# Window attention behind a group norm: pixels centred as they are split, values from fp32r passes, reciprocals by log and exp

**Profile.** The page is one execution under the profiler, slowest core; times in us unless marked ns, Lnnn a source line. Parts: engine busy times, 40 slices in busy tenths (PEclk is TensorE's granted clock), DMA queues, the critical chain, the costliest instruction groups (busy, mean ns, idle before and its releaser), DMA issues. The chain is left out here.

```text
span 641.1 us, 42151 instructions; the slowest of 8 cores (639.0 to 641.1 us)
## 1 busy us (share of the span) xinstructions
PE 569.9 (89%) x19201; PEld 523.9 (82%) x19201; DVE 576.0 (90%) x524; ACT 459.5 (72%) x643; POOL 537.3 (84%) x277
## 2 busy tenths in 40 slices
PE   0863177899999999999999999999999999999997
PEld 0563146899999999999999999999999999999985
DVE  2877874899999999999999999999999999999986
ACT  0001005888888888888888888888888888888883
POOL 9002003899999999999999999999999999999993
PEclk9976677999999999999999999999999999999999
DMA  8999920001333333333333333311111111000013
GB/s 236 330 324 322 326 90 1 1 1 50 100 101 100 100 101 101 100 101 101 100 100 101 101 100 101 100 51 51 51 50 50 51 50 50 37 39 38 38 75 128
DMA packets 13276, 64.85 MB, mean 101 GB/s; under 512 B 1472, under 2 KB 3392, under 8 KB 13248
## 3 DMA queue, kind: packets, MB, share of 16 engines
q1 hardware_dynamic: 13248, 64.56, 31.2%
HBM read 38.86 MB, written 25.69 MB: 101 GB/s over the span
## 5 line engine op out<-in xcount | busy, mean ns | idle before, releaser
L317 POOL TENSOR_TENSOR att<-expd,rden 128x1568 f32<-128x1568 f32 x63 | 223.0, 3540 | 0.0
L735 DVE RECIPROCAL rden<-den 128x392 f32<-128x392 f32 x64 | 166.6, 2603 | 12.1 <-POOL den L310 5.5
L283 POOL TENSOR_TENSOR xn_low<-pixels,xn_high 128x784 fp32r<-128x784 f32 x64 | 119.0, 1860 | 42.5 <-ACT xn_high L343 42.5
L303 POOL TENSOR_TENSOR half<-expd 128x784 f32<-128x784 f32 x64 | 120.9, 1889 | 8.9 <-ACT expd L410 8.7
L529 PE MATMUL ps_scores<-queries,keys 32*64 32x49 f32 x8448 | 103.7, 232 | 22.7 <-issue 10.8
L720 DVE TENSOR_REDUCE smax<-ps_scores 128x392 f32<-128x1568 f32 x64 | 113.8, 1778 | 10.8 <-PE ps_scores L529 10.8
L529 PEld LDWEIGHTS ps_scores<-queries,keys 32*64 32x64 f32 x8448 | 96.9, 133 | 31.1 <-issue 31.1
L727 DVE TENSOR_TENSOR expd<-smax,ps_scores 128x1568 f32<-128x1568 f32 x64 | 114.4, 1787 | 2.2
L539 PEld LDWEIGHTS ps_out<-att,values 49*32 49x32 f32 x7936 | 78.6, 105 | 23.9 <-issue 23.9
L410 ACT ACTIVATE expd<-expd 128x1568 f32<-128x1568 f32 x64 | 96.2, 1503 | 0.8 <-DVE expd L727 0.8
L539 PE MATMUL ps_out<-att,values 49*32 49x49 f32 x7936 | 85.6, 213 | 5.8 <-issue 4.3
(11 more groups left out here) (81 smaller groups left out, 975.0 us busy)
## 6 DMA issues: line engine op xcount, KB each, us to landing
pixels<-x SPq DMA_DIRECT2D x47, 784.0 KB, 19.5
out<-pixels SPq DMA_DIRECT2D x30, 784.0 KB, 5.0
out<-pixels SPq DMA_DIRECT2D x8, 196.0 KB, 2.1
pixels<-x SPq DMA_DIRECT2D x4, 196.0 KB, 21.2
w_qkv<-w_qkv_t SPq DMA_DIRECT2D x1, 192.0 KB, 8.7
w_proj<-w_proj_t SPq DMA_DIRECT2D x1, 64.0 KB, 8.7
group<-group_mean SPq DMA_DIRECT2D x1, 64.0 KB, 8.9
```

Of the source, the lines that this page charges most:

```text
L283: pool.tensor_tensor(xn_low[:, u % RING, :], unit_pixels(u), plain(xn_high[:, u % RING, :]), ALU.subtract).then_inc(s_low, 1)
L303: pool.tensor_tensor(half[:, :, :], a[:, 0:2, :], a[:, 2:4, :], ALU.add).then_inc(s_half, 1)
L317: pool.tensor_tensor(att[:, u % RING, :, :], expd[:, u % EXPS, :, :], rden[:, u % 2, :].unsqueeze(1).broadcast_to([P, NH, PN]), ALU.mult). ...
L735: dve.reciprocal(rden[:, u % 2, :], den[:, u % 2, :]).then_inc(s_r, 1)
```

**Starting point.**

| | before |
|---|---|
| median of 3 runs | 641.83 us (641.17 to 642.42) |
| profiled execution: span of its slowest core | 641.1 us |
| spans of the 8 cores | 639.0 to 641.1 us |
| VectorE busy, share of the span | 576.0 us, 90% |
| TensorE busy (matmuls) | 569.9 us, 89% |
| GpSimd busy | 537.3 us, 84% |
| ScalarE busy | 459.5 us, 72% |
| VectorE busy in 160 to 400 us | 230.83 of 240 us |
| TensorE busy in 160 to 400 us | 235.23 of 240 us |
| GpSimd busy in 160 to 400 us | 237.72 of 240 us |
| ScalarE busy in 160 to 400 us | 207.07 of 240 us |
| GpSimd low part of the pixels, one unit | 1.86 us |
| VectorE reciprocal, one unit | 2.60 us |
| VectorE low part of the attended (784 elements), one unit | 0.91 us |

**Task.**

```python
def conv(x, w_qkv, w_proj):            # x: (8, 128, 224, 224), float32
    xw = x.reshape(B, C, nWh, 7, nWw, 7).transpose(0, 2, 4, 1, 3, 5).reshape(Bwin, C, 7, 7)
    qkv = einsum('bcxy,oc->boxy', xw, w_qkv).reshape(Bwin, 3*C, 49).transpose(0, 2, 1)
    q, k, v = split(qkv, 3, axis=2)                       # 4 heads of 32 channels
    scores = einsum('bnhd,bmhd->bnmh', q, k) * 32 ** -0.5
    attn = softmax(scores, axis=-1)                       # over the last axis: the 4 heads
    out = einsum('bnmh,bmhd->bnhd', attn, v)              # back to (B, C, H, W)
    return einsum('bchw,oc->bohw', out, w_proj)

def gn(v):                                                # 32 groups of 4 channels
    return (v - mean) / sqrt(var + 1e-5)                  # over the group's channels and all pixels

y = x + conv(gn(x), w_qkv, w_proj)
```

**Modification.** The pixels are centred (minus the group mean) while they are split: ScalarE writes the high part with a bias, VectorE the low part. The parts now lie in 64-wide slots of one window each, the weights of all of queries, keys and values are scaled and split, and there is no bias. The values come from three fp32r passes over these parts, 128 columns each. The denominator's reciprocal moves from VectorE to ScalarE, as Ln and then Exp with scale -1, under one table set. Keys, queries and scores read 49 columns of each window; the matmuls of keys and queries run over 50 columns a window (400 in all). The order of stages changes on every engine, and the special path of the last four units goes.

```diff
-            def low_part(u):
-                pool.wait_ge(s_xh, u + 1)
-                pool.tensor_tensor(xn_low[:, u % RING, :], unit_pixels(u), plain(xn_high[:, u % RING, :]),
-                                   ALU.subtract).then_inc(s_low, 1)
...
-            steps([(sum_halves, -2), (sum_heads, -2), (next_low_part, 1), (normalise_attention, -3)])
...
+            steps([(normalise_attention, -1), (sum_halves, 0), (sum_heads, 0)])
...
-                act.wait_ge(s_k_ps, 2 * (LEAD + u - RING + 1))
-                act.activation(xn_high[:, u % RING, :], unit_pixels(u), ACT.Copy).then_inc(s_xh, 1)
+                act.wait_ge(s_v_ps, 2 * (LEAD + u - RING + 1))
+                act.activation(xn_high[:, u % RING, :, 0:N], by_window(unit_pixels(u)), ACT.Identity,
+                               bias=minus_mean[:, :]).then_inc(s_xh, 1)
...
-            def normalise(u):
-                loaded(u)
-
-                act.wait_ge(s_v_ps, 2 * (LEAD + u - RING + 1))
-                act.activation(unit_tokens(u), by_window(unit_pixels(u)), ACT.Identity,
-                               scale=coef[:, 0:1], bias=coef[:, 1:2]).then_inc(s_xn, 1)
...
-                act.activation(queries[:, u % RING, o * TOK:(o + 1) * TOK], ps[:, 0:TOK],
-                               ACT.Identity, bias=bias[:, 0:1]).then_inc(copied, 1)
+                act.activation(by_window(queries[:, u % RING, o * TOK:(o + 1) * TOK]),
+                               windows_in(ps)[:, :, 0:N], ACT.Copy).then_inc(copied, 1)
...
+            def log_of_denominator(u):
+                act.wait_ge(s_den, u + 1)
+                act.activation(rden[:, u % 2, :], den[:, u % 2, :], ACT.Ln).then_inc(s_ln, 1)
+
+            def reciprocal(u):
+                act.wait_ge(s_ln, u + 1)
+                act.activation(rden[:, u % 2, :], rden[:, u % 2, :], ACT.Exp,
+                               scale=-1.0).then_inc(s_r, 1)
...
-            steps([(copy_first_k, 0), (copy_first_q, 0), (copy_second_q, 0), (copy_second_k, 0),
-                   (normalise, -2), (copy_attended, -4), (next_high_part, 2), (exp, -1),
-                   (copy_first_v, -2), (copy_second_v, -2)], NUNIT - 1)
...
+            steps([(reciprocal, -4), (copy_first_v, -3), (copy_second_v, -3), (copy_attended, -5),
+                   (copy_first_k, -1), (copy_first_q, -1), (exp, -3), (copy_second_q, -1),
+                   (copy_second_k, -1), (next_high_part, 0), (log_of_denominator, -3)])
...
-                high = xn_high[:, u % RING, o * TOK:(o + 1) * TOK]
-                low = xn_low[:, u % RING, o * TOK:(o + 1) * TOK]
...
+                high = xn_high[:, u % RING, o * OCT:(o + 1) * OCT, 0:EVEN]
+                low = xn_low[:, u % RING, o * OCT:(o + 1) * OCT, 0:EVEN]
...
             def project_v(u, o, ps):
+                w_high = w_parts[:, 0, 2 * C:3 * C]
+                w_low = w_parts[:, 1, 2 * C:3 * C]
                 for a in range(PAIRS // 2):
                     w = o * OCT + 2 * a
-                    mm = pe.matmul(ps[:, a * C:(a + 1) * C],
-                                   xn[:, u % 2, w:w + 2, :].rearrange("p j n -> p (j n)"),
-                                   w_qkv[:, 2 * C:3 * C], start=True, stop=True)
-                return mm
+                    to = ps[:, a * C:(a + 1) * C]
+                    pe.matmul(to, two_windows(xn_low, u, w), w_high, start=True, stop=False)
+                    pe.matmul(to, two_windows(xn_high, u, w), w_high, start=False, stop=False)
+                    mm = pe.matmul(to, two_windows(xn_high, u, w), w_low, start=False, stop=True)
+                mm.then_inc(s_v_ps, 1)
...
-                            mm = pe.matmul(ps_s[j * HALF:(j + 1) * HALF, h, a * N:(a + 1) * N],
-                                           keys[rows, u % RING, t:t + HALF],
+                            mm = pe.matmul(ps_s[j * HALF:j * HALF + N, h, a * N:(a + 1) * N],
+                                           keys[rows, u % RING, t:t + N],
...
-                first_k(t)
-                first_q(t)
-                with pe.If(turn >= ATTEND_FROM):
-                    project_second(t - 5)
-                second_q(t)
-                second_k(t)
-                with pe.If(turn >= ATTEND_FROM):
-                    attend(t - 4)
-                scores(t)
-                with pe.If(turn >= VALUES_FROM):
-                    first_v(t - 2)
-                    second_v(t - 2)
-                    project_first(t - 4)
...
+                with pe.If(turn < TURNS):
+                    first_k(1)
+                    first_q(1)
+                    second_q(1)
+                    second_k(1)
+                with pe.If(turn >= 2):
+                    project_first(1 - PROJECT_BEHIND)
+                    project_second(1 - PROJECT_BEHIND)
+                with pe.If(turn < TURNS):
+                    banks_read(s_q_copied[1])
+                    first_v(1 - VALUES_BEHIND)
+                    banks_read(s_k_copied[1])
+                    second_v(1 - VALUES_BEHIND)
+                with pe.If(turn >= 1):
+                    attend(1 - ATTEND_BEHIND)
+                with pe.If(turn < TURNS):
+                    scores(1)
...
+            def low_part(u):
+                dve.wait_ge(s_xh, u + 1)
+                dve.scalar_tensor_tensor(xn_low[:, u % RING, :, 0:N], by_window(unit_pixels(u)),
+                                         minus_mean[:, :], plain(xn_high[:, u % RING, :, 0:N]),
+                                         ALU.add, ALU.subtract).then_inc(s_low, 1)
...
-            def reciprocal(u):
-
-                dve.wait_ge(s_den, u + 1)
-                dve.reciprocal(rden[:, u % 2, :], den[:, u % 2, :]).then_inc(s_r, 1)
...
-            steps([(add_first_residual, -5), (add_second_residual, -5), (reciprocal, -2),
-                   (low_of_attended, -4), (max_of_heads, 0), (subtract_max, 0)])
...
+            steps([(add_first_residual, -5), (add_second_residual, -5), (subtract_max, -2),
+                   (next_low_part, 0), (low_of_attended, -4), (max_of_heads, -1)])
```

More of the change, by code:

```diff
@@ L48, in window_attention_groupnorm_kernel @@
     LATE_STEPS = 4
[L49 to L51 removed]
+    BETWEEN, VAR, DEV, GROUP_STEPS = 2, 3, 4, 5
+    PADS = 12
     LEAD = 2
[L57 to L59 removed]
+    TURNS = NUNIT // 2
+    ZERO_TURN = 2
+    VALUES_BEHIND, ATTEND_BEHIND, PROJECT_BEHIND = 1, 3, 4
     ctx = ExitStack()
@@ L93, in window_attention_groupnorm_kernel @@
         minus_half = sb("minus_half", [P, 1])
-        coef = sb("coef", [P, 2])
+        coef = sb("coef", [P, 1])
         pixels = sb("pixels", [P, SLOTS, STRIP])
[L97 to L103, removed]
+        xn_high = sb("xn_high", [P, RING, UNIT, HALF], FP32R)
+        xn_low = sb("xn_low", [P, RING, UNIT, HALF], FP32R)
+        keys = sb("keys", [P, RING, UTOK])
+        queries = sb("queries", [P, RING, UTOK])
         values = sb("values", [P, RING, PAIRS, C])
@@ L197, in loads_before, with steps @@
             return (2 if s < SLOTS else 3) - (s % SLOTS == counted[-1])
[L201 to L207, removed]
+        def steps(stages):
             offsets = [offset for _, offset in stages]
-            for t in range(-max(offsets), end):
+            for t in range(-max(offsets), NUNIT - min(offsets)):
                 for stage, offset in stages:
@@ L237, in _ @@
             sp.wait_ge(s_bn, STRIPS).then_inc(s_warm, 1)
[L238 to L243, removed]
+            for s in range(STRIPS - 1):
+                sp.wait_ge(s_o_ps, LEAD + (s + 1) * UPS + 1)
                 sp.dma_start(out[:, s * STRIP:(s + 1) * STRIP],
@@ L249, in _ @@
                     load(s - 1 + SLOTS)
[L250 to L257, removed]
+            for g in range((STRIPS - 1) * PIECES, STRIPS * PIECES):
+                if g < 2 * (NUNIT - 1):
+                    sp.wait_ge(s_o_ps, LEAD + NUNIT)
+                else:
+                    sp.wait_ge(s_done, g - 2 * (NUNIT - 1) + 1)
+                sp.dma_start(out[:, g * TOK:(g + 1) * TOK],
+                             octet_pixels(g)).then_inc(s_st[SLOTS - 1], 16)
+            for slot in range(SLOTS - 1):
+                sp.wait_ge(s_st[slot], 32)
+            sp.wait_ge(s_st[SLOTS - 1], 16 * (1 + PIECES))
         @block.gpsimd
         def _(pool):
-            pool.memset(xn[:, :, :, :], 0.0).then_inc(s_pad, 1)
-            pool.memset(plain(xn_high[:, :, :]), 0.0).then_inc(s_pad, 1)
-            pool.memset(plain(xn_low[:, :, :]), 0.0).then_inc(s_pad, 1)
+            pool.memset(plain(xn_high[:, :, :, :]), 0.0).then_inc(s_pad, 1)
+            pool.memset(plain(xn_low[:, :, :, :]), 0.0).then_inc(s_pad, 1)
             pool.memset(keys[:, :, :], 0.0).then_inc(s_pad, 1)
@@ L279, in _ @@
                                ALU.subtract).then_inc(s_pl, 1)
-            def low_part(u):
-                pool.wait_ge(s_xh, u + 1)
-                pool.tensor_tensor(xn_low[:, u % RING, :], unit_pixels(u), plain(xn_high[:, u % RING, :]),
```

(146 more changed lines are left out.)

167 lines of the change are left out of this document (53 added, 114 removed).

**Effect.** Slower: a run takes 21.8% more time than it did.

| | before | changed |
|---|---|---|
| median | 641.87 us (4 runs, 641.17 to 642.42) | 783.12 us (4 runs, 781.21 to 784.61) |
| ratio | | 1.218 (95% interval 1.212 to 1.225) |
| profiled span, slowest core | 641.1 us | 780.9 us |

The change makes the kernel 141 us slower. The page of the changed kernel: first the span and the busy time of each engine, with its share; then three of the costliest groups, in the columns of the earlier trace rows.

The account below looks back on a forecast made before the run. It took the steady stretch of about 60 units as the bound: 7.0 us through ScalarE plus 2.9 us of values, given as 9.8 us a unit, 1.5 us more, times 60 is 90 us; predicted 730 us, range 665 to 775.

Parts of the forecast that it names:

- largest term: TensorE's values: 24 instructions instead of 16, each with a fresh 128-column load, 24 x 0.12 = 2.9 us a unit.
- a cycle through ScalarE: ScalarE's passes from one unit's values' end until the next values may start: about 7.0 us; TensorE's own work needs 6.3.
- the two ends: The kernel's ramp and tail, taken to roughly cancel, so nothing was added to the 90 us.
- the 1.1 us of the forecast: Extra TensorE time a unit for the values, 2.9 us against 1.8 us before.
- Both other prices that the forecast named: Value matmuls at 0.07 us, loads hidden (values 1.7 us, kernel 619 us), or 0.23 us (5.5 us, nearly 890 us).
- this late copy: Ahead of the values: the first values wait for a copy that ScalarE makes behind the 1.5 us exp.
- the first keys' copy: On TensorE: nothing stands between first and second queries any more, so it waits for the key copy; no separate size.
- Ramp and tail roughly cancel.: Start and end of the kernel: changes there were taken to offset each other, adding nothing to the 90 us.
- ScalarE's busy time: ScalarE loses a normalisation and gains two passes over 392 elements; its total stays near 7.5 us a unit.
- The relief of VectorE and GpSimd: VectorE loses the 2.6 us reciprocal and gains about 0.9 us; GpSimd loses the low part, 1.86 us.

**Why the prediction was wrong.**

The forecast was slower, 730 us in a range of 665 to 775; the kernel took 783.1 us. Direction and largest term were right. The time fell outside the range because two steps failed: the waits of the new order were taken for a cycle through ScalarE and set too low, and the two ends were put at nothing. The sum was also added up low: its 7.0 and 2.9 us are 9.9 us a unit and not 9.8, which would have made about 739 us, still inside the range.

**The values.** The forecast had 24 matmuls of 128 columns, each bound by its weight load at 0.12 us, 2.9 us a unit. They issue 0.112 us apart and take 2.8 us from first start to the attend group, so this term held. That the load is what binds is an estimate from rows: at the rate of the 392-column passes, 0.18 us each, 128 columns would pass in 0.06 us. The Trainium skill (TensorE: Matmul & The Clock Gate, "LDWEIGHTS (loading the stationary operand)") gives the loading time as columns / 1.2 ns, 107 ns for 128 columns. The distance of 0.112 us between starts is close to that; the record of one such load holds 193 ns, and that of one of 32 columns 107 ns where the formula has 27. The passes are the largest single cause of the slowdown: with them alone, in the old order, the kernel took 691.5 us, 49 us more than before; with plain fp32 values in the new order it took 726.5 us, 57 us less than with the passes. A unit loses 0.8 us by them, less than the 1.1 us of the forecast. In the old order the values took 0.94 us more (2.73 against 1.79) and the steps behind them gave some 0.15 us back; in the new order plain fp32 values would have taken 1.97 us and not 1.8. Both other prices that the forecast named (0.07 us and 0.23 us a matmul) are ruled out by the 0.112 us.

**The waits, the step that failed.** The forecast added ScalarE's passes from the end of one unit's values to the copies ahead of the next values, got 7.0 us, and took that as the cycle. Measured are 7.47 us outside the values, and ScalarE's chain from one unit's values to the next is not what sets them; only its short stretch behind a unit's own keys tells, in the first point below. With the reciprocal back on VectorE, 1.0 us less a unit on ScalarE, the kernel took 789.5 us, the steady pace did not move by more than 0.01 us (10.28 us a unit) and ScalarE waited more for TensorE. That 7.0 came out near 7.47 is luck. Against the kernel before, TensorE lost 1.0 us a unit outside the values where the forecast had 0.7, and most of it in its own sequencer:

- 0.57 us once in two units ahead of the values of the even unit (TensorE's loop takes two units a turn, the even one first). A wait for a copy that ScalarE makes behind the 1.5 us exp ended when the last of the six queued projection matmuls had just started, and two branches came after it. With the even unit's values under one branch, and none behind the wait, the kernel took 758.9 us, and with the exp moved behind the copies, all branches kept, 762.1 us: 24 and 21 us less than 783.1 us. The forecast had named this late copy but priced it as a mere wait and not as what it does to the branches behind it.
- 0.57 us of idle time once in two units where the loop turns (the step of the scores is 2.00 us there and 1.53 us in the other unit). In the changed order 128 short score matmuls stand ahead of the turn, in the old order three projections of 0.18 us each. The trace shows the hole in all kernels with the new order and not in the old one. That the place of the turn is its cause was argued and not tried.
- about 0.27 us a unit for the first keys' copy, which the forecast had named. With a projection moved into it, on top of the single branch, the stall went and a longer one came, 770.7 us against 758.9 us.
- about 0.14 us more from the attend group to the scores, and 0.1 us for 400 columns instead of 392 in twelve matmuls. These are read from the trace only, and so is the size of the keys' stall. The smaller score loads gave back about 0.1 us (1.43 against 1.54 us for the group).

The Trainium skill (Advanced Engine Details and Errata, "Control Flow Timing") has a compare-and-branch at about 108 ns. By this the two further branches ahead of the even values would be an estimated 0.2 us; the hole that vanished with them was 0.57 us, so the measurement decides, and what makes up the rest was not found.

**"Ramp and tail roughly cancel."** They cost 13 us more than before: 9 us in the first units, 5 us at the end, 1 us gained ahead. In 115 to 135 us the granted clock was 0.52 against 1.00, close to its lower level of 1.2 GHz, after TensorE had been busy for 7.4 of 10 us with its waits in the fill. The kernel before had been busy for 7.0 of the same 10 us and stayed at 1.00, so why the clock fell here stays open. The last units run short groups with 2 to 3 us of waiting between them, at a granted clock of 0.64 from 753 us on, where the old special path of the last four units stayed at 1.00. How much of the 9 and 5 us is clock and how much is waiting was not separated.

**The sum.** Forecast: 1.5 us x 60 units = 90 us. Measured: 2.01 us x 63 = 127 us (63 steps between 64 units), and 13 us at the ends. ScalarE's busy time, which the forecast left near 7.5 us a unit, was 7.2 us before and 6.8 us after (459.5 and 436.8 us over 64 units); nothing in the sum hangs on it. The main cause of the measured outcome is thus twofold: the value passes, some 50 to 57 us of the 141, and the new order's waits and branches on an engine that had no slack, of which 0.3 us a unit (about 20 us) is shown by two independent runs and the rest, some 50 us in the steady part, is read from steps and holes in the trace. That rest is in the steps outside the values, since 84 us of the slowdown stayed in the run with plain fp32 values; which of them costs what was not tried one by one. The relief of VectorE and GpSimd could not pay, because TensorE worked without a pause before and is on the path for every microsecond that it is given.

**What to carry to other kernels.**

Where several engines are near full, moving work off all but one of them pays nothing if that one gains work: take the pace from the stream of the engine that never pauses, instruction by instruction, and price matmuls with a short moving side by what their weight load leaves between two starts (0.112 us here for 128 columns, where the length alone would give 0.06). Price an order by where its waits end: in this kernel a wait that ended late held the sequencer, and the branches behind it, free elsewhere, became a hole. A hole of that kind is closed from either side, by earlier data or by fewer branches, and a stage moved into a stall needs its own inputs checked first.

**What was not expected of the hardware.**

- A plain fp32 matmul of 128 columns costs two instructions about 0.12 us apart, an fp32r one of 128 columns one of 0.112 us: at this width an fp32r pass costs a little under half of the full fp32 matmul, so three of them are 1.4 to 1.5 times as dear (2.82 against 1.97 us in the new order, 2.73 against 1.79 us in the old one). At 392 columns a pass takes 0.18 us.
- Three branches between the two octets of values cost nothing in the changed kernel (the 0.11 us step goes on across them, with 12 matmuls queued), while two branches behind a late wait cost over half a microsecond. On the same stream a branch was worth nothing or, behind such a wait, up to 0.3 us (0.57 us for the two).
- ScalarE copies 128x392 from PSUM in 0.50 us as a plain copy and took 0.59 us with the bias before the change; the hole after every 49 elements of the source, new with the change, did not make it dearer. The Ln and the Exp of 128x392 took 0.51 and 0.53 us, so the pair costs 1.04 us against 2.60 us for VectorE's reciprocal.
